# Rotary cross attention's tables, key stacks and values made in earlier stages, and stage ends rebuilt

## What was changed

The position tables are made by GpSimd and ScalarE at the end of layer 0. Keys and values are projected, turned, split and stacked inside the Mamba stage, and written into one tile, keys, which lasts for the whole program; layer 0's probabilities, and tiles of the attention and expert stages, now lie in it as well. The cross attention stage keeps the queries alone. A stage now leaves its semaphores to be cleared at the beginning of the next one, without a second meeting of the engines, except behind layer 0 and at the program's end. The row statistics for the next stage's normalisation, which some stages took at their own beginning, are taken tile by tile at the end of the stage before (Tail). The cross attention's output is turned, projected and added tile by tile. Calls of keep_busy are added at stage ends and in front of the experts, and made fewer at the beginning of two stages. The loads of the attention stage's weights are not touched.

```diff
+    def begin_stage(self):
+
+
+        if self.ended:
+            self.nc.clear_and_free_semaphores(self.ended)
+        self.ended = []
+        return self.nc.Block()
+
     def end_stage(self):
-
-        self.nc.clear_and_free_semaphores(self.sems)
+        self.ended, self.sems = self.sems, []
+
+    def clear(self):
+        self.nc.clear_and_free_semaphores(self.ended)
         self.nc.all_engine_barrier(sem_only=True)
-        self.sems = []
+        self.ended = []
...
+class Tail:
+
+
+    def __init__(self, core, name, kind="layer"):
+        self.core, self.kind = core, kind
+        self.s_add, self.s_stats, self.s_mv = (core.sem(name + "_tail_" + n) for n in ("added", "stats", "moments"))
+        self.s_ve, self.s_rstd = core.sem(name + "_tail_variances"), core.sem(name + "_tail_rstds")
+
+    def vector(self, e, wait_for, banks):
+        core = self.core
+        for t in range(NT):
+            wait_for(e, t)
+            e.tensor_tensor(core.x[:, t, :], core.x[:, t, :], banks[t], ALU.add).then_inc(self.s_add, 1)
+            e.wait_ge(self.s_add, t + 1)
+            e.bn_stats(core.stats[:, t, :], core.x[:, t, :]).then_inc(self.s_stats, 1)
+        for t in range(NT):
+            e.wait_ge(self.s_stats, t + 1)
+            e.bn_aggr(core.mv[:, t, :], core.stats[:, t, :]).then_inc(self.s_mv, 1)
+        e.wait_ge(self.s_mv, NT)
+        var = core.mv[:, :, 1]
+        e.tensor_scalar(core.ve[:], var, LN_EPS, None, ALU.add).then_inc(self.s_ve, 1)
+        if self.kind == "both":
+            e.wait_ge(self.s_ve, 1)
+            e.scalar_tensor_tensor(core.ve2[:], core.ve[:], LN_EPS, var, ALU.mult, ALU.add).then_inc(self.s_ve, 1)
+
+    def gpsimd(self, e):
+        core = self.core
+        both = self.kind == "both"
+        of, to = (core.ve2, core.rstd2) if both else (core.ve, core.rstd)
+        e.wait_ge(self.s_ve, 1 + both)
+        e.tensor_tensor(to[:], of[:], core.minus_half[:, 0:NT], ALU.pow).then_inc(self.s_rstd, 1)
+
...
+    def load_positions(self, e, d):
+        e.dma_start(self.pos[:].rearrange("p t c -> p (t c)"), d["pos"]).then_inc(self.s_pos, 16)
+
+    def gpsimd_angles(self, e):
+        turns, whole, s_rt = self.turns, self.whole, self.s_rt
+        e.wait_ge(self.s_pos, 16)
+        arg = turns[:].rearrange("p n t (c i m) -> p n t c i m", c=2, i=2)
+        for i in range(2):
+            for m in range(2):
+                f = ROPE_BASE ** (-i / 2)
+                e.tensor_scalar(arg[:, 0, :, :, i, m], self.pos[:], f, PI / 2, ALU.mult, ALU.add)
+                ins = e.tensor_scalar(arg[:, 1, :, :, i, m], self.pos[:], (2 * m - 1) * f, None, ALU.mult)
+        ins.then_inc(s_rt, 1)
+        e.wait_ge(s_rt, 1)
+        e.tensor_scalar(whole[:], turns[:], 1 / (2 * PI), ROUND, ALU.mult, ALU.add).then_inc(s_rt, 1)
+        e.wait_ge(s_rt, 2)
+        e.tensor_scalar(whole[:], whole[:], ROUND, -2 * PI, ALU.subtract, ALU.mult).then_inc(s_rt, 1)
+        e.wait_ge(s_rt, 3)
+        e.tensor_tensor(turns[:], turns[:], whole[:], ALU.add).then_inc(s_rt, 1)
+        e.wait_ge(s_rt, 4)
+        e.tensor_scalar(turns[:], turns[:], SIN_END, -SIN_END, ALU.min, ALU.max).then_inc(s_rt, 1)
+
+    def scalar_tables(self, e):
+        e.wait_ge(self.s_rt, 5)
+        e.activation(self.trig[:], self.turns[:], ACT.Sin).then_inc(self.s_rt, 1)
+
+    def gpsimd_scale(self, e):
+        e.wait_ge(self.s_rt, 6)
+        e.tensor_scalar(self.trig_q[:], self.trig[:, :, 0:NT, :], self.SCALE, None, ALU.mult).then_inc(self.s_trig_q, 1)
+
     def load(self, e, d):
         blocks = lambda a: a.rearrange("(k p) o -> p k o", p=P)
-        e.dma_start(self.pos[:], d["pos"].rearrange("(t p) c -> p t c", p=P)).then_inc(self.s_pos, 16)
         e.dma_start(self.wk[:], blocks(d["L1_xattn_Wkv"][:, 0:D])).then_inc(self.s_wk, 16)
...
+class RopeKeys:
+
+
+    NH, HDIM, PITCH, PLACES, HV = 32, 8, 64, 6, 32
+    BANKS, STACK_BANKS = (6, 7), (2, 3)
+    HIGH, MIDDLE, LOW = slice(1, 6, 2), slice(2, 5, 2), 0
+
...
+    def gpsimd_set(self, e):
+        hd = self.HDIM
+        e.memset(self.parts[:, :, :, 0:hd], 0.0).then_inc(self.s_set, 1)
+        e.memset(self.parts[:, :, :, (1 + self.PLACES) * hd:], 0.0).then_inc(self.s_set, 1)
+        e.wait_ge(self.s_set, 1)
+        e.memset(self.parts[:, :, :, 0:1], 1.0).then_inc(self.s_set2, 1)
+        e.memset(self.v_b[:, :, :, hd:], 1.0).then_inc(self.s_set2, 1)
+
+    def tensor_project(self, e):
+        for bank, w, arrived, done in ((self.BANKS[0], self.rope.wk, self.rope.s_wk, self.s_pk),
+                                       (self.BANKS[1], self.rope.wv, self.rope.s_wv, self.s_pv)):
+            e.wait_ge(arrived, 16)
+            for j in range(2):
+                mm = e.matmul(self.core.ps[:, bank, j * D:(j + 1) * D], self.ctxT[:, j * P:(j + 1) * P], w[:, 0, :],
+                              start=True, stop=True)
+            mm.then_inc(done, 1)
+
+    def vector_take(self, e):
+        nh = self.NH
+        e.wait_ge(self.s_pk, 1)
+        e.wait_ge(self.rope.s_rt, 6)
+        product = self.core.ps[:, self.BANKS[0], :].rearrange("p (j h c) -> p j h c", j=2, c=8)
+        tab = lambda n, a, st: self.rope.trig[:, n, NT:2 * NT, None, a:8:st].to_broadcast([P, 2, nh, 8 // st])
+        o0, o1 = (self.part[:, i, :].rearrange("p (j h c) -> p j h c", j=2, c=8) for i in range(2))
+        e.tensor_tensor(o0, product, tab(0, 0, 1), ALU.mult).then_inc(self.s_ro, 1)
+        e.tensor_tensor(o1[:, :, :, 0:8:2], product[:, :, :, 1:8:2], tab(1, 0, 2), ALU.mult).then_inc(self.s_ro, 1)
+        e.tensor_tensor(o1[:, :, :, 1:8:2], product[:, :, :, 0:8:2], tab(1, 1, 2), ALU.mult).then_inc(self.s_ro, 1)
+        e.wait_ge(self.s_pv, 1)
+        e.wait_ge(self.s_set2, 2)
+        e.tensor_copy(self.v_b[:, :, :, 0:self.HDIM], self.core.ps[:, self.BANKS[1], :]
+                      .rearrange("p (k h c) -> p k h c", k=2, c=self.HDIM)).then_inc(self.s_vc, 1)
+        e.wait_ge(self.s_ro, 3)
+        e.tensor_tensor(self.raw[:], self.part[:, 0, :], self.part[:, 1, :], ALU.add).then_inc(self.s_raw, 1)
+
+    def wait_taken(self, e):
+        e.wait_ge(self.s_ro, 3)
+        e.wait_ge(self.s_vc, 1)
+
+    def high(self, e):
+        e.wait_ge(self.s_raw, 1)
+        return self.place(self.HIGH), self.repeated(self.raw[:], 3)
+
+    def middle(self, e):
+        e.wait_ge(self.s_rest, 1)
+        return self.place(self.MIDDLE), self.repeated(self.rest[:], 2)
+
+    def vector_remainder(self, e):
+        e.wait_ge(self.s_hi, 1)
+        e.tensor_tensor(self.heads(self.rest[:]), self.heads(self.raw[:]), self.place(self.HIGH.start),
+                        ALU.subtract).then_inc(self.s_rest, 1)
+
+    def vector_low(self, e):
+        e.wait_ge(self.s_mid, 1)
+        e.tensor_tensor(self.place(self.LOW), self.heads(self.rest[:]), self.place(self.MIDDLE.start),
+                        ALU.subtract).then_inc(self.s_lo, 1)
...
+    def tensor_stack(self, e, c):
+        if c == 0:
+            e.wait_ge(self.s_set, 2)
+            e.wait_ge(self.s_set2, 2)
+            e.wait_ge(self.s_lo, 1)
+        if c >= 2:
+            e.wait_ge(self.s_cp, c - 1)
+        out = self.bank_of(c).rearrange("p (g j t) -> p g j t", g=4, j=2)
+        for g in range(4):
+            for j in range(2):
+                a = (4 * c + g) * 2
+                mm = e.transpose(out[:, g, j, :], self.parts[:, j, a:a + 2, :].rearrange("p h r -> p (h r)"), self.ident16[:])
+        mm.then_inc(self.s_st, 1)
+
+    def vector_copy(self, e, c):
+        e.wait_ge(self.s_st, c + 1)
+        e.tensor_copy(self.stacks[:, 4 * c:4 * c + 4, :], self.bank_of(c).rearrange("p (g t) -> p g t", g=4))\
+            .then_inc(self.s_cp, 1)
+
+
+def stacks_and_values(core):
+    return (core.keys[:, 0:2048].bitcast(BF16).rearrange("p (g t) -> p g t", g=16),
+            core.keys[:, 2048:4096].rearrange("p (k h c) -> p k h c", k=2, c=RopeKeys.HV))
...
@@ -315,13 +493,10 @@
         @block.gpsimd
         def _(e):
-            behind.gpsimd(e, B - 1)
             e.tensor_copy(ident16[:], core.ident[:]).then_inc(s_id, 1)
-            e.memset(parts[:, :, :, :, 0:hd], 0.0).then_inc(s_zero, 1)
-            e.memset(parts[:, :, :, :, KR:PITCH], 0.0).then_inc(s_zero, 1)
-            e.wait_ge(s_zero, 2)
-            e.memset(parts[:, 1, :, :, 0:1], 1.0).then_inc(s_zero, 1)
-            e.memset(v_b[:, :, :, hd:HV], 1.0).then_inc(s_ones, 1)
+            e.wait_ge(s_n, NT)
...
                     if i == NORM_AT:
-                        core.keep_busy(e, 12, AV_BANK)
+                        core.keep_busy(e, 3, AV_BANK)
                         turn(b, "norm", (s_n, 2 * b + 2))
...
@@ -455,26 +628,28 @@
                         core.keep_busy(e, 3, AV_BANK)
                         project(b, "q", wq, KD, of_norm)
                         core.keep_busy(e, 12, AV_BANK)
-                    if i == K_AT:
-                        e.wait_ge(s_wk, 16)
-                        project(b, "k", wk, 1, src)
-                    if i == V_AT:
```

(149 more changed lines are left out.)

242 lines of the change are left out of this document (92 added, 150 removed).

## The computation

```python
def _L1_xattn_ref(x, ctx, pos_map, ctx_pos_map, Wq, Wkv, Wout, bout):
    DIM, N_HEADS, HEAD_DIM, ROPE_BASE = 256, 32, 8, 10000.0      # B, N, CTXN = 2, 256, 256
    def apply_axial_rope(x, pos):
        ...
        freqs = ROPE_BASE ** (-jnp.arange(half, dtype=x.dtype) / half)
        ang = pos[..., :, None] * freqs
        cos = jnp.cos(ang)[:, :, None, :, :]
        sin = jnp.sin(ang)[:, :, None, :, :]
        ...
        out = jnp.stack([x1 * cos - x2 * sin, x1 * sin + x2 * cos], axis=-1)
        return out.reshape(b, n, h, d)
    q = (x @ Wq).reshape(b, n, N_HEADS, HEAD_DIM)
    k, v = jnp.split(ctx @ Wkv, 2, axis=-1)
    ...
    q = apply_axial_rope(q, pos_map)
    k = apply_axial_rope(k, ctx_pos_map)
    logits = jnp.einsum('bqhd,bkhd->bhqk', q, k) * scale
    w = jax.nn.softmax(logits, axis=-1)
    attn = jnp.einsum('bhqk,bkhd->bqhd', w, v)
    ...
    return attn @ Wout + bout

x = x + _L0_attn_ref(_layernorm(x), ...)          # layer 0: self attention,
x = x + _L0_xattn_ref(_layernorm(x), ctx_1024, ...)   # attention over channels with ctx_1024,
x = x + _L0_ffn_ref(_layernorm(x), ...)           # gated MLP with requantised weights
x = x + _L1_attn_ref(_layernorm(x), ...)          # layer 1: Mamba block,
x = x + _L1_xattn_ref(_layernorm(x), ctx_1024, fside_BxSx2_0, fside_BxSx2_0, ...)   # rotary cross attention,
x = x + _L1_ffn_ref(_layernorm(x), ...)           # causal attention of 32 heads, then 32 experts and a shared one
```

## Where the time went without the edit

| | before |
|---|---|
| device time, median of 3 (lowest to highest) | 374.01 us (374.01 to 391.83) |
| profiled execution: its own time / span | 375.34 us / 373.6 us |
| spans of the 8 cores | 361.6 to 373.6 us |
| busy, PE / DVE / ACT / POOL | 85% / 59% / 52% / 24% |
| Mamba's end, 154 to 168 us: PE busy, granted clock | 7.81 of 14 us, 0.76 |
| cross attention up to the first shifted scores, 168 to 195 us: DMA share, rate, PE busy, clock | 0.89, 277 GB/s, 22.28 of 27 us, 0.94 |
| cross attention behind, 195 to 233 us: PE busy, clock | 30.78 of 38 us, 0.82 |
| cross attention's end, 233 to 242 us: PE busy, clock | 5.16 of 9 us, 0.79 |
| experts, 322 to 374 us: PE busy, clock | 45.31 of 52 us, 0.89 |
| GB/s in four slices of 9.34 us from 168 to 205 us, then the next slice | 213, 275, 360, 251, then 2 |

### Its profile

One profiled execution on the slowest core, in us unless ns is written; L12 is line 12 of the kernel. 1 busy time (PEld: TensorE's weight loads), 2 busy tenths in 40 slices (PEclk: granted clock), 3 DMA queues, 4 the chain that ended last, 5 costly groups with the idle time before them and its releaser, 6 DMA issues. The chain is left out here.

```text
span 373.6 us, 5622 instructions; the slowest of 8 cores (361.6 to 373.6 us)
## 1 busy us (share of the span) xinstructions
PE 316.4 (85%) x1994; PEld 218.8 (59%) x1994; DVE 220.6 (59%) x511; ACT 193.5 (52%) x375; POOL 89.1 (24%) x102
## 2 busy tenths in 40 slices
PE   5996999998978987766996978596979999499996
PEld 2643655555946766443542433374779987388885
DVE  2579799526525993428675650238867663568631
ACT  1146599715519996523435684113454754486641
POOL 3432200001012574006000000014475571114210
PEclk9567799989999999968998698899989999779999
DMA  6243300156030000006996000076000000399000
GB/s 176 64 105 79 78 2 2 31 182 252 2 99 1 2 1 3 0 0 213 275 360 251 2 2 0 2 258 297 0 2 2 0 2 0 117 326 403 2 0 14
DMA packets 14501, 33.66 MB, mean 90 GB/s; under 512 B 4931, under 2 KB 6793, under 8 KB 13450
## 3 DMA queue, kind: packets, MB, share of 16 engines
q1 hardware_dynamic: 14474, 33.31, 26.9%
HBM read 30.97 MB, written 0.14 MB: 83 GB/s over the span
## 5 line engine op out<-in xcount | busy, mean ns | idle before, releaser
L56 PE MATMUL ps<-nothing 128*128 128x512 bf16 x123 | 32.4, 403 | 5.6 <-PEq L70 3.8
L2258 DVE SCALAR_TENSOR_TENSOR m_acc<-ps,m_conv_w,m_acc 128x256 f32<-128x256 f32 x47 | 21.0, 479 | 8.8 <-ACT m_acc L2171 7.7
L574 DVE TENSOR_REDUCE x_nmax<-ps 128x2 bf16<-128x512 f32 x32 | 20.1, 685 | 10.3 <-PE ps L350 10.3
L104 POOL TENSOR_TENSOR row_rstd<-row_var,minus_half 128x2 f32<-128x2 f32 x4 | 2.8, 696 | 94.0 <-DVE row_var L94 94.0
L2607 ACT ACTIVATE a_prob<-a_prob,a_nmax 128x128 f32<-128x128 f32 (+1 forms) x32 | 14.3, 448 | 21.0 <-DVE a_nmax L2687 20.9
L2023 PE MATMUL ps<-m_ln_T,m_win 128*128 128x262 f32 (+1 forms) x96 | 23.1, 387 | 1.4 <-DVE m_acc L2258 1.2
L56 PEld LDWEIGHTS ps<-nothing 128*128 128x128 bf16 x123 | 11.4, 102 | 18.9 <-issue 9.0
L887 PE MATMUL ps<-nf_steps,nf_take 128*64 128x384 bf16 (+1 forms) x192 | 19.9, 326 | 1.3 <-DVE nf_steps L1045 0.9
L2023 PEld LDWEIGHTS ps<-m_ln_T,m_win 128*128 128x128 f32 x96 | 17.5, 189 | 5.1 <-DVE m_acc L2258 2.1
L486 ACT ACTIVATE x_probT<-ps 128x512 f32<-128x512 f32 x32 | 17.3, 593 | 4.2 <-PE ps L366 3.9
L1045 DVE TENSOR_SCALAR nf_steps<-nf_both,nf_levels 128x1280 bf16<-128x1280 bf16 (+1 forms) x36 | 19.4, 577 | 0.2
(11 more groups left out here) (391 smaller groups left out, 838.8 us busy)
## 6 DMA issues: line engine op xcount, KB each, us to landing
e_we<-in_experts SPq DMA_DIRECT2D x3, 1536.0 KB, 12.4
a_wq<-in_a_wq SPq DMA_DIRECT2D x8, 512.0 KB, 14.0
a_wo<-in_a_wo SPq DMA_DIRECT2D x8, 512.0 KB, 14.3
a_wq<-in_experts SPq DMA_DIRECT2D x2, 1536.0 KB, 11.0
a_wo<-in_experts SPq DMA_DIRECT2D x2, 1536.0 KB, 17.9
nf_both<-nf_raw SPq DMA_DIRECT2D x12, 176.0 KB, 3.2
m_win<-in_m_winT SPq DMA_DIRECT2D x2, 1024.0 KB, 8.4
a_wk_wv_rot<-in_experts SPq DMA_DIRECT2D x1, 1536.0 KB, 21.5
```

Source lines behind the costliest of these rows:

```text
L56: e.matmul(self.ps[:, bank, :], self.nothing[:], self.nothing[:, None, :].to_broadcast([P, 4, P]), start=True, stop=True)
L574: e.tensor_reduce(nmax[:, c % 2, :, col], score_bank(n).rearrange("p (j k) -> p j k", j=2), AX.X, ALU.max, negate=True).then_inc(s_nm, 1)
L2258: ins = e.scalar_tensor_tensor(out, chan[:, :, HIST - back:WIDE - back], conv_w[:, c, TAPS - 1 - back:TAPS - back], out, ALU.mult, ALU.add)
```

## Forecast, written ahead of the run

Weight loads ahead of the row maxima were taken to bound the shifted scores, hiding the shorter opening. Sum: 374.0 + 1.8 (later start) - 2.5 (cross attention's end) - 2.6 (experts) - 0.4 (attention's end) = 370.3 us, range 364.5 to 374.5.

## Measured

Change in run time: +1.7%.

| | before | after |
|---|---|---|
| device time of undisturbed launches (the others) | 374.01, 374.01 us (391.83, 386.64) | 380.36, 380.53 us (387.50, 390.69) |
| ratio after / before, 95% interval | | 1.0173, 1.0128 to 1.0219 |
| profiled execution / its slowest core | 375.34 / 373.6 us (core 1) | 380.36 / 378.6 us (core 7) |
| busy, PE / DVE / ACT / POOL | 85 / 59 / 52 / 24% | 84 / 58 / 50 / 26% |

The account below looks back on a forecast made before the run.

Parts of the forecast that it names:

- the saved opening of the cross attention: Cross attention without key work: first scores about 6 us sooner, but shifted scores stay 34.4 us behind the stage's start.
- The later start of the cross attention stage: Work taken on by the Mamba stage, less savings at the stage change, starts the cross attention 1.8 us later.
- the key stacks' copies: Mamba stage: four stack copies in front of its normalisation cost about 1.0 us.
- the delayed pair of products: Mamba stage: the key chain delays its second pair of products by about 0.8 us.
- statistics, meeting and clock: Into cross attention: row statistics and power cost about 1.8 us; no second meeting saves 0.4, higher-clock projection 1.4 us.
- The cross attention's end: Projection and normalisation behind cross attention: work by tiles, with statistics before the meeting, saves about 2.5 us.
- The gain in the experts: First expert matmuls, 0.43 us each against 0.23 us later: keeping TensorE busy through the stage change saves about 2.6 us.
- the attention's end: End of the attention stage, before the experts: a gain of 0.4 us.
- its strongest way to a slower kernel: Cross attention: TensorE, idle some 10 us, runs much at low clock, experts' clock does not rise; about 378 us.

## Looking back

### Why the prediction was wrong, and what it had right

**The cause of the slower time is a step that the prediction did not have.** It priced the opening of the Mamba stage at nothing, and that stage grew by 3.34 us there. The change puts four memsets of GpSimd (constant places of the key parts, ones beside the values), from 101.31 to 103.89 us on core 7, right beside VectorE's normalisation of the two tiles, with which the stage begins. The normalisation took 2.96 us in place of 0.73 us, the first of its two instructions 2.64 us in place of 0.41 us. TensorE waited 2.7 us for it; the granted clock was 0.50 behind that, from 104.8 to 108.2 us, and the first four convolution matmuls took 1.83 us in place of 1.12 us (on the eight cores 1.12 to 1.94 us). On the mean of eight cores the stretch from the normalisation to the first mixing grew from 36.20 to 39.54 us. With one wait that puts the same memsets behind the normalisation, an undisturbed core (granted clock of 0.90 or more) took 367.7 us in place of 371.6 us; the kernel before takes 367.4 us. The same wait, added where the small transfers of the row maxima were issued by ScalarE, gave 3.4 us a core. So this accounts for nearly all of the loss against the kernel before; why the 3.7 us of gain that were forecast did not come either is told further down. The Trainium skill, page "SBUF — State Buffer", section "SBUF: two separate sides", says that VectorE in a mode that uses both ports and GpSimd take a shared pair of SBUF ports by an exclusive lock, each for a whole instruction, and that the loser stands still. The trace agrees that the loser stands still: one instruction was held for 2.64 us, until 0.15 us behind the last memset's end, and the one behind it took 394 ns. But it was held over four memsets in a row and not one. That the ports are the reason was not tested apart from the memsets' place. The warning stood in the profile of before, core 1, in the cross attention stage:

```profile
172.24 1.57 POOL L324 MEMSET x_v_b<- 128x1536 f32 x1
...
172.55 1.76 DVE L563 TENSOR_SCALAR x_ln_n<-x,row_moments,row_rstd 128x256 f32<-128x256 f32 x2
```

The same kind of instruction on two tiles took 1.76 us there, beside the last of four memsets, and 0.73 us in the Mamba and attention stages, where none ran beside it.

**That the saved opening of the cross attention would be hidden behind the weights was right.** The forecast was that first scores come some 6 us sooner behind the stage's start, and that the shifted scores do not, since their row maxima travel behind 10 MB of weights. Measured: first scores 7.30 us sooner (21.51 to 14.21 us), the wait from them to the shifted scores 8.35 us longer (14.04 to 22.39 us). So the shifted scores came 1.05 us later behind the stage's start, where no change was forecast; no run shows why. The runs show that the weights in front of the small transfers (those that bring the row maxima into the query stacks) are the cause of the wait: with half of the weights issued behind the small transfers the shifted scores started 23.5 us behind the stage's start and no longer 36.6 us, and the kernel with the change and its memsets moved took 0.951 (0.942 to 0.960) of the time of before; the kernel before with the same half moved took 0.984 (0.977 to 0.991). Between these two lie 8.7 us a core: the change is worth that much once half of the weights are out of the rows' way and no memset stands beside the normalisation. With the memsets moved alone it is worth nothing (367.7 against 367.4 us a core). The Trainium skill, page "DMA: Bandwidth & Descriptors", section "Queues, rings and completion order", says that SyncE and ScalarE each have their own ring on each of the same 16 DMA engines, which take turns between them by packet. Runs with the small transfers on ScalarE agree: rows issued in the midst of the weights were there for the matmul after 6.3 us, against 11.7 us on SyncE's queue behind them. That move gave a core 5.3 us where the shifted scores came 12.1 us sooner, as issuing took ScalarE 1.2 us in each of eight units.

**The later start of the cross attention stage was forecast at 1.8 us and was 4.0 us** (161.72 to 165.75 us). Of its terms the key stacks' copies in front of the Mamba stage's own last normalisation were right (1.0 forecast, 1.19 measured), the delayed pair of products was too large (0.8, against 0.29), and statistics, meeting and clock together gave 0.60 us where they were to cancel. The 3.34 us of the convolutions were missing.

**The cross attention's end was right in size, partly by luck:** 2.5 us forecast, 2.34 us measured. The forecast read a projection of 3.60 us on the profiled core; on the mean of eight cores it took 2.73 us before and 1.97 us after, so it gave 0.8 us and the rest of the end 1.6 us. It also read 3.4 us from the addition's end to the normalisation, where the trace has 3.6 us.

**The gain in the experts was wrong:** 2.6 us were forecast for matmuls at the full clock, and from the attention's residual addition to the end 0.26 us came. The matmuls did follow at 0.23 us in place of 0.43 us. The granted clock of the ten microseconds behind the turned rows rose from 0.64 to 0.68 to the full clock, on all cores, and on core 7 the fourth group of three of these matmuls came 2.70 us sooner behind the turned rows: the gain itself was there. But PE then met another limit: it waited 1.6 us for VectorE's low parts of the weights, a wait that the slower matmuls had hidden, and from the twelfth group on 0.2 to 0.3 us of the gain were left. The 14 fillers (matmuls on an unused tile, which are to keep the clock up) in front of the stage's transposes took 3.18 us and made the turned rows come 0.20 us later. For the attention's end 0.4 us were forecast; 0.05 us came, since the engines met behind the last of six fillers (ended at 326.92 us on core 7), not behind the addition (326.15 us).

**Two smaller losses were not forecast:** the stretch from the shifted scores to the output projection, +1.73 us, and the attention stage, +0.77 us. They are for the most part fillers that the change put in, read from the traces of all eight cores and not tested by a run. From the last product with the values to the output projection it took 4.75 us on every core in place of 3.55 us (+1.20 us), as the matmuls that turn the last normalised heads stand behind twelve fillers, 2.75 us together: they start 1.74 us behind the heads and not 0.15 us. The two kernels with half of the weights late show the same 4.75 and 3.55 us. In the attention stage 0.48 us are lost in front of the first scores, where two fillers, 0.59 us together, stand in front of the first projection. What is left, 0.53 us of the first loss and 0.29 us of the second, no run explains.

The prediction named as its strongest way to a slower kernel that TensorE, idle in front of the shifted scores, runs on at the low clock. TensorE was idle there for 11.7 us or more on every core, and four of eight cores took 36.6 to 37.1 us for the stretch, at a granted clock of 0.75 to 0.79, and four 34.3 to 34.7 us, at 0.84 or 0.85. But before the change six cores took 34.1 to 34.9 us at 0.78 to 0.80 and two 32.2 and 32.4 us at 0.85 or 0.86: the mean clock is 0.81 in both kernels. So the clock goes with the spread between cores, and not with the difference between the two kernels.

### What to carry to other kernels

Work moved off a critical chain into an idle engine still has neighbours: before placing memsets, casts or copies of GpSimd, look for what VectorE does beside them, and put them behind short critical instructions, with a wait if need be. When a stretch is made shorter, ask what else its end waits for; here small transfers that the next step needs were issued behind 10 MB that nobody needed yet, and a core took 367.8 us before, 362.0 us with the order of issue changed alone, 367.7 us with the work saved and the memsets moved alone, and 353.3 us with both. A matmul that gets faster by its clock gains only down to the next engine that feeds it. Fillers keep their place in TensorE's order: put in front of work that becomes ready while they run, or in front of a meeting, they cost what they outlast it by (1.2 us in one place here).

### What the runs showed of the hardware that was not expected

- A normalising instruction of VectorE that started 0.08 us behind a memset of GpSimd was held for 2.64 us, over four memsets in a row, longer than any single one of them (0.38 to 1.57 us); the next, behind the memsets, took 394 ns. So it was on three of the eight cores; on the five others the first took 1.04 us, over two memsets, and the second 1.82 us, to the end of the last. Both ways the two together took 2.8 to 3.0 us.
- A pair of 1 KB transfers costs the issuing ScalarE 1.17 us of its own time, about as much as the two exponentials of 128x512 behind it (1.08 us).
- SyncE's issues of 512 KB transfers took 0.57 to 0.98 us for the first five and mostly 1.03 to 2.90 us for the eleven behind, with many of them underway, so that the small transfer behind them was issued 7.7 us after its data was ready.
